# Building the score stacks of three attention layers with DMAs through DRAM, in 64 array rows a head

**Profile.** One profiled execution on the slowest core, in us unless ns is written; L12 is line 12 of the kernel. 1 busy time (PEld: TensorE's weight loads), 2 busy tenths in 40 slices (PEclk: granted clock), 3 DMA queues, 4 the chain that ended last, 5 costly groups with the idle time before them and its releaser, 6 DMA issues.

```text
span 4187.5 us, 55674 instructions
## 1 busy us (share of the span) xinstructions
PE 3611.4 (86%) x17962; PEld 1891.5 (45%) x17962; DVE 2472.0 (59%) x4878; ACT 1497.1 (36%) x2793; POOL 72.4 (2%) x68
## 2 busy tenths in 40 slices
PE   5798998899889888889978989888988888988898
PEld 3434555334443455533444344543445345554344
DVE  4655466755565646665556465667465835566845
ACT  0275411362137531146114643124512455212541
POOL 0000000000000000000000000000000000000000
PEclk7799898899889988899978999789997999979999
DMA  3000000000000000000000000000000000000000
GB/s 99 1 8 7 2 3 14 31 2 6 29 2 7 7 1 16 1 31 2 6 29 2 7 7 1 16 1 31 2 6 29 2 11 3 1 16 1 31 1 8
DMA packets 38077, 49.67 MB, mean 12 GB/s; under 512 B 23438, under 2 KB 28314, under 8 KB 36378
## 3 DMA queue, kind: packets, MB, share of 16 engines
q0 software_dynamic: 6656, 28.31, 2.1%
q1 hardware_dynamic: 31130, 17.65, 1.6%
HBM read 40.97 MB, written 4.98 MB: 11 GB/s over the span
## 4 chain that ended last, share of the span: by engine, by line
PE 66%; DVE 19%; issue 8%; ACT 5%; DMA 1%; DVEq 0%; SPq 0%; ACTq 0%
PE bank L1133 66%; DVE mx L882 3%; ACT stacks L616 2%; ACT probs L628 2%; DVE mx L879 1%; DVE stat L733 1%; DVE stat L735 1%; DVE stat L737 1%; DVE osum L830 1%; DVE Vp L868 1%; ACT stacks L612 1%; DMA x<-in_L_attn_X 1%; DVE osum L834 1%; DVE xc L743 1%; DVE wsp L815 0%
## 5 line engine op out<-in xcount | busy, mean ns | idle before, releaser
L1133 PE MATMUL bank<-stacks 128*128 128x512 bf16 (+3 forms) x3072 | 817.5, 368 | 128.9 <-DVE mx L882 42.7
L628 ACT ACTIVATE probs<-bank 128x512 f32<-128x512 f32 (+3 forms) x1536 | 738.8, 551 | 251.1 <-PE bank L1133 248.8
L882 DVE TENSOR_REDUCE mx<-bank 128x2 f32<-128x1024 f32 x512 | 601.1, 1220 | 157.7 <-PE bank L1133 156.0
L1133 PEld LDWEIGHTS bank<-stacks 128*128 128x128 bf16 x3072 | 279.0, 100 | 774.5 <-ACT probs L628 368.2
L585 ACT ACTIVATE osum<-bank 128x512 f32<-128x512 f32 x296 | 176.6, 597 | 923.8 <-PE bank L1133 922.7
L1133 PE MATMUL bank<-probs,Vp 128*32 128x512 f32 (+3 forms) x3072 | 369.4, 553 | 1.5 <-ACT probs L628 1.5
L1133 PE MATMUL bank<-h,window 128*128 128x512 f32 x640 | 343.7, 623 | 3.5 <-DVE osum L830 3.5
L1133 PE MATMUL bank<-probs,stackb 128*64 128x256 bf16 (+1 forms) x2304 | 299.4, 333 | 34.6 <-DVE Vp L868 33.0
L1133 PE MATMUL bank<-osum,window 128*128 128x512 f32 x576 | 311.1, 628 | 10.1 <-DVE osum L839 10.1
L830 DVE SCALAR_TENSOR_TENSOR osum<-osum,bank 128x512 f32<-128x512 f32 x296 | 202.1, 683 | 144.9 <-ACT osum L585 143.7
L839 DVE SCALAR_TENSOR_TENSOR osum<-osum,bank 128x512 f32<-128x512 f32 x296 | 203.6, 688 | 140.7 <-PE bank L1133 123.2
(11 more groups left out here) (211 smaller groups left out, 4175.5 us busy)
## 6 DMA issues: line engine op xcount, KB each, us to landing
window<-in_L_ffn_w POOLq DMA_DIRECT2D x12, 1024.0 KB, 7.1
window<-in_L_ffn_ew POOLq DMA_DIRECT2D x12, 512.0 KB, 6.7
window<-in_L_ffn_w POOLq DMA_DIRECT2D x12, 256.0 KB, 4.0
stacks<-in_constants SPq DMA_DIRECT2D x1, 3072.0 KB
x<-in_L_attn_X SPq DMA_DIRECT2D x9, 256.0 KB, 2.6
out_dram<-osum SPq DMA_DIRECT2D x128, 16.0 KB
stacks<-out_dram SPq DMA_DIRECT2D x8, 256.0 KB, 2.6
window<-in_L_ffn_e_win POOLq DMA_DIRECT2D x4, 512.0 KB, 5.7
```

The source lines that it names most:

```text
L628: run(z.probs[:, 4 * (n % 2) + c, q], B[(4 * n + c) % 3][:, q], ACT.Exp, scale=cfg["scale"]).then_inc(*act.tell("prob"))
L882: v.tensor_reduce(z.mx[:, qt - 1:qt + 1, u], z.bank[:, n % 4 - 1:n % 4 + 1, :], AX_X, ALU.max).then_inc(*dve.tell("bank_read"))
L1133: return t_eng.matmul(out, lhsT, rhs, start=start, stop=stop, **kw)
```

**Timings so far.**

| | before |
|---|---|
| time, median of 3 (lowest to highest) | 4191.12 us (4179.98 to 4191.91) |
| span of the profiled execution (no other time was recorded for it) | 4187.5 us |
| PE busy | 3611.4 us, 86% |
| PEld busy | 1891.5 us, 45% |
| DVE busy | 2472.0 us, 59% |
| ACT busy | 1497.1 us, 36% |
| POOL busy | 72.4 us, 2% |
| the chain that ended last | PE 66%, DVE 19%, issue 8%, ACT 5%, DMA 1% |
| ACT L616, key stacks to SBUF | 384 times, 280.0 us |
| ACT L612, query stacks to SBUF | 192 times, 116.7 us |
| DVE L868, values of the chunk attention moved to their places | 128 copies of 287 ns on average |

**Task.**

```python
# L1 attention: one projection q is query, key and value; heads are cut by a plain reshape
q = jnp.einsum('bse,oe->bso', x, wq) + bq
qh = q.reshape(HEADS, b, s, hd)            # a "head" holds 32 tokens of all 16 feature groups
attn = jax.nn.softmax(jnp.einsum('hbqd,hbkd->hbqk', qh, qh) / math.sqrt(emb), axis=-1)
# L1 dense path: causal
scores = jnp.einsum('bqhd,bkhd->bhqk', q, k) / np.sqrt(hd)
scores = jnp.where(causal, scores, jnp.finfo(scores.dtype).min)
# L3 attention: full
scores = jnp.einsum('bhsd,bhtd->bhst', q, k) / jnp.sqrt(jnp.asarray(D, x.dtype))
w = jax.nn.softmax(scores, axis=-1)
o = jnp.einsum('bhst,bhtd->bhsd', w, v)
```

**Change tried.** The parts of queries and keys are written to DRAM by DMA, six slots a feature, and read back into stacks in which a head owns 64 partitions: even heads 0 to 63, odd heads 64 to 127. A score product reads 48 of them (50 with the maxima) and keys are kept once. Heads alternate in the first pass. The chunk attention (L1) sends its projection through DRAM first, which puts its heads in the order of the others, so that its values come from four transposes. The causal mask is added by VectorE as it takes the maxima, and GpSimd zeroes the future in the probabilities. The turns are written out instead of looped, so waits compare with constants. Constants that are no longer used go.

```diff
--- before.py
+++ after.py
...
-PRODUCTS = ((0, 0), (0, 1), (1, 0), (0, 2), (2, 0), (1, 1))
+SLOTS = 6
+Q_RUNS = ((0, 3, 0), (3, 2, 1), (5, 1, 2))
+K_RUNS = ((0, 3), (3, 2), (5, 1))
...
-def run_turn(stream, first, when, turn):
-    when.turn = turn
-    second = stream(1, When(turn))
-    while advance(first, 1):
-        advance(second, 1)
-    when = When(turn + 1)
-    first = stream(0, when)
-    for _ in range(LAG):
-        advance(first, 1)
-        advance(second, 1)
-    assert not advance(second)
-    return first, when
...
+def run_turns(stream, first):
+    for turn in range(TURNS):
+        second = stream(1, turn)
+        while advance(first, 1):
+            advance(second, 1)
+        if turn + 1 < TURNS:
+            first = stream(0, turn + 1)
+            for _ in range(LAG):
+                advance(first, 1)
+                advance(second, 1)
+        else:
+            advance(second)
+        assert not advance(second)
...
-        upperb = sb("upperb", [P, P], BF16)
-        lowerb = sb("lowerb", [P, P], BF16)
+        upperb = sb("upperb", [P, S], BF16)
+        onesb = sb("onesb", [2, UNITS // 2, S], BF16)
         selb = sb("selb", [P, 8, P], BF16)
...
-            z.Q, z.K = z.stacks[:, 0], (z.stacks[:, 1], z.stacks[:, 2])
+            z.Q, z.K = z.stacks[:, 0], z.stacks[:, 1]
...
+            z.rows_dram = [nc.dram_tensor(f"rows_dram_{i}_{side}", (P, SLOTS, S), BF16).ap() for side in range(2)]
+            z.chunk_dram = nc.dram_tensor(f"chunk_dram_{i}", (P, S), F32).ap()
...
             return slice(P * kt if causal else 0, S)
-        def q_stack(z, u):
-            return z.Q[:, u // 2, :]
-        def k_stack(z, u):
-            return z.K[u % 2][:, u // 2, :]
+        def q_stack(z, u, rows):
+            return z.Q[64 * (u % 2):64 * (u % 2) + rows, u // 2, :]
+        def k_stack(z, u, rows):
+            return z.K[64 * (u % 2):64 * (u % 2) + rows, u // 2, :]
...
+                def raise_stacks(cfg):
+                    if cfg["chunk"]:
+                        sp_eng.wait_ge(sems["qsent"], sp.next("qsent"))
+                        dma(z.chunk_dram, z.qsent[:]).then_inc(*sp.tell("ostaged", 16))
+                        sp_eng.wait_ge(sems["ostaged"], sp.next("ostaged", 16))
+                        for d in range(HD):
+                            dma(z.qback[d:P:HD, :].rearrange("c (j t) -> c j t", t=32),
+                                z.chunk_dram.rearrange("(j d) (c t) -> d c j t", d=HD, t=32)[d]).then_inc(*sp.tell("oback", 16))
+                        yield from idle(RELAY)
+                    yield from idle(SPLITTING)
+                    sides = 1 if cfg["chunk"] else 2
+                    for side in range(2):
+                        if side < sides:
+                            sp_eng.wait_ge(sems["split"], sp.next("split"))
+                        parts, rows = z.parts[:, side % sides], z.rows_dram[side]
+                        if side == 0:
+                            for slot, n, part in Q_RUNS:
+                                dma(rows[:, slot:slot + n, :],
+                                    parts[:, part:part + 1, :].broadcast_to([P, n, S])).then_inc(*sp.tell("qrows", 16))
+                            for odd in range(2):
+                                dma(z.K[64 * odd + STACK:64 * odd + ROWS, :, :], onesb[:]).then_inc(*sp.tell("raised", 16))
+                        else:
+                            for slot, n in K_RUNS:
+                                dma(rows[:, slot:slot + n, :], parts[:, 0:n, :]).then_inc(*sp.tell("krows", 16))
+                    for side, (rows, stack) in enumerate((("qrows", z.Q), ("krows", z.K))):
+                        sp_eng.wait_ge(sems[rows], sp.next(rows, 48))
+                        source = z.rows_dram[side].rearrange("(g o d) s n -> o (d s) g n", o=2, d=HD)
+                        for odd in range(2):
+                            dma(stack[64 * odd:64 * odd + STACK, :, :], source[odd]).then_inc(*sp.tell("raised", 16))
+                    yield from idle(STACKING)
...
+                def cut_future(z, count, n):
+                    pool_eng.wait_ge(z.sems["prob"], count.at("prob", 4 * GROUPS * NT + 4 * n + 4))
+                    kt = n % NT
+                    diagonal = z.probs[:, 4 * (n % 2):4 * (n % 2) + 4, P * kt:P * kt + P]
+                    pool_eng.affine_select(diagonal, diagonal, [[0, 4], [1, P]], ALU.is_ge, never, base=0,
+                                           channel_multiplier=-1).then_inc(*count.tell("cut"))
+                never = pool_eng.to_reg(0.0)
                 for z, count in zip(Z, pool):
+                    for n in range(GROUPS * NT):
+                        cut_future(z, count, n)
...
-                    sides = 1 if cfg["chunk"] else 2
-                    for side in range(sides):
+                    if cfg["chunk"]:
                         act_eng.wait_ge(sems["proj"], act.next("proj"))
-                        bias = cfg["bq"] if side == 0 else cfg["bk"]
-                        run(z.parts[:, side, 0, :], B[side], ACT.Identity,
-                            **({} if bias is None else {"bias": bias})).then_inc(*act.tell("part1"))
-                    yield from idle(SPLITTING)
-                    for n in range(UNITS):
-                        pair, side = divmod(n, 2)
-                        if cfg["chunk"]:
-                            def unit_pair(stack):
-                                return stack.rearrange("p c (j t) -> p j c t", t=32)[:, 2 * pair:2 * pair + 2]
-                            src = B[n % 4].rearrange("p (j c t) -> p j c t", j=2, t=32)
-                        else:
-                            def unit_pair(stack):
-                                return stack[:, pair, :]
-                            src = B[n % 4]
-                        act_eng.wait_ge(sems["raised"], act.next("raised"))
-                        if side == 0:
-                            run(unit_pair(z.Q), src, ACT.Copy).then_inc(*act.tell("stacked"))
-                        else:
-                            for odd in range(2):
-                                run(unit_pair(z.K[odd]), src, ACT.Identity, scale=C["own"][:, odd:odd + 1],
-                                    bias=C["carry"][:, odd:odd + 1]).then_inc(*act.tell("stacked"))
-                            yield
+                        run(z.qsent, B[0], ACT.Identity, bias=cfg["bq"]).then_inc(*act.tell("qsent"))
+                        yield from idle(RELAY)
+                        act_eng.wait_ge(sems["oback"], act.next("oback", 16 * HD))
+                        run(z.parts[:, 0, 0, :], z.qback, ACT.Copy).then_inc(*act.tell("part1"))
+                    else:
+                        for side in range(2):
+                            act_eng.wait_ge(sems["proj"], act.next("proj"))
+                            bias = cfg["bq"] if side == 0 else cfg["bk"]
+                            run(z.parts[:, side, 0, :], B[side], ACT.Identity,
+                                **({} if bias is None else {"bias": bias})).then_inc(*act.tell("part1"))
...
                     chunk, causal = cfg["chunk"], cfg["causal"]
                     sides = 1 if chunk else 2
+                    if chunk:
+                        yield from idle(RELAY)
+                        v.wait_ge(sems["oback"], dve.next("oback", 16 * HD))
                     for side in range(sides):
                         bias = cfg["bq"] if side == 0 else cfg["bk"]
                         part, rest = z.parts[:, side], z.residue[:, side, :]
                         v.wait_ge(sems["part1"], dve.next("part1"))
-                        if bias is None:
+                        if chunk:
+                            tt(rest, z.qback, part[:, 0, :], ALU.subtract).then_inc(*dve.tell())
+                        elif bias is None:
                             tt(rest, B[side], part[:, 0, :], ALU.subtract).then_inc(*dve.tell())
                         else:
                             stt(rest, B[side], bias, part[:, 0, :], ALU.add, ALU.subtract).then_inc(*dve.tell())
                         v.wait_ge(*dve.own())
                         v.tensor_copy(part[:, 1, :], rest).then_inc(*dve.tell())
                         v.wait_ge(*dve.own())
-                        tt(part[:, 2, :], rest, part[:, 1, :], ALU.subtract).then_inc(*dve.tell())
+                        tt(part[:, 2, :], rest, part[:, 1, :], ALU.subtract).then_inc(*dve.tell("split"))
                     yield
                     v.wait_ge(sems["vtm"], dve.next("vtm"))
-                    if chunk:
-                        vt = B[2].rearrange("p (i k j d) -> p i k j d", i=NT, k=NT, j=4)
-                        vd = z.Vp[:, :, :, :].rearrange("p k (i c) w -> p k i c w", c=4)
-                        for c in range(4):
-                            for j in range(4):
-                                v.tensor_copy(
```

(140 more changed lines are left out.)

50 lines of the change are left out of this document (22 added, 28 removed).

**Outcome.** Slower: a run takes 2.9% more time than it did.

The changed kernel takes 4310.72 us (median of 4 runs, 4291.16 to 4318.33), against 4191.51 us of the kernel before in the same comparison: a ratio of 1.029, with a 95% interval from 1.025 to 1.032. It is slower, where a gain of 371 us had been forecast.

The account below looks back on a forecast made before the run. The prediction took TensorE to bound the kernel: 4191 - 340 - 60 (copies and register waits) - 75 + 96 + 30, about 3840 us, set at 3820 since removed copies also end TensorE waits; range 3600 to 4040 us.

Parts of the forecast that it names:

- That TensorE bounds the kernel: Whole kernel: TensorE holds most of the chain of waits and is busy for 86% of the span.
- That two thirds of the 509 us of removed products, 340 us, would show: TensorE: of 509 us of stacking and causal-mask products removed, near 340 us shows, as the chain is two thirds TensorE.
- That few array rows cost nothing: Score products: no cost of fewer rows was counted; alternating array halves entered only as an overlap gain of about 75 us.
- That the overlap of heads brings a step from 2.83 us to what VectorE needs: Second-pass steps: falls to two maxima, 2 x 1.22 us; over half of 384 steps, about 75 us gained.
- That transfers of 16 us an attention would show for only 4 us: Stack transfers through DRAM: the other stream's steps hide nearly all; 4 us for each of 24 attentions, 96 us.
- That masks, cuts and the chunk relay cost about 30 us beyond cover: Maxima with added mask, GpSimd cuts before value products, chunk attention's relay: together perhaps 30 us not hidden.
- The strongest way to a slower kernel: TensorE waits for stacks; all transfers, relay and cuts show, 584 us against 509: 4270 us; chance of slower 0.09.

**Why the prediction was wrong.**

**The main cause.** The change is slower because its stack transfers collide with small DMAs that were there before: those that carry minus the maxima through DRAM. TensorE waited 226.5 us for them where it had waited 13.0 us. The change itself had cut the steps between the split and the first score pass from eight to four. With eight again, which moves the two apart, this wait was 86.4 us, the one for the stacks fell from 45.8 us to nothing, and the kernel took 4131.8 us instead of 4310.7, 1.6% less than the kernel before. The second cause is the clock: a score product on 48 or 50 array rows instead of 128 brings down TensorE's granted clock, from 0.889 to 0.779 on the mean. With products on all 128 rows again and nothing else changed the kernel took 4225.0 us, clock 0.838. With both undone it took 4085.6 us. So the two explain 225 of the 491 us between the forecast and the measured time. The other 266 us stay with both undone; 75 us of them are the gain from overlap that was forecast and that products on all rows cannot have.

**That TensorE bounds the kernel** was right: 86% busy, and most of the chain.

**That two thirds of the 509 us of removed products, 340 us, would show** was the step that failed by size. It took a product's duration as fixed. TensorE's busy time fell by only 229.5 us, and its idle time rose by 355.6 us. In the trace the engine was busy at half clock for 1346 us where it had been for 759, which at half speed is about 294 us more, by this count. Even with the collision gone and all rows in use, busy time was 3324.3 us of 4077.4, 287 us less than before, idle time 177 us more, and the clock 0.849: a gain of 108 us where this step alone had counted 340. Of the idle time, 67 us more are waits for the maxima's DMAs (80.1 instead of 13.0 us) and 31.5 us waits for the chunk relay. That the removed products had covered such waits fits this, but no run separates it, nor what holds the clock under 0.889 in that version.

**That few array rows cost nothing** was not said but assumed; the rows entered the sum only as a gain from overlap, 75 us. That was the second step that failed. In the kernel before, score products on the 64 rows of their own head, a change that drops only products with zeros, cost 421 us: 4609.7 us, clock 0.812, with TensorE busy 88% of the time. In one stretch of 108 us it was 97% busy at a clock of 0.55.

**That the overlap of heads brings a step from 2.83 us to what VectorE needs** was right. Eight score products took 1.48 us instead of 1.90, and the step was about 2.4 us. The gain was then paid back in the second passes that have no first pass beside them: there a step went, in the stretch compared, from 2.40 to 3.69 us, with TensorE 94% busy both times and the clock down from 1.00 to 0.64.

**That transfers of 16 us an attention would show for only 4 us** was right for what it counted. TensorE waited 45.8 us for the stacks, where 96 us were allowed. What failed is what it left out: the maxima's DMAs stood at nothing in the sum. The other stream's relay of the maxima is cut in two by the twelve stack DMAs, which SyncE issues in program order: the second half left 9 us after the first, and TensorE could start 9 us after that. Moving the relay to ScalarE's queue lowered the wait to 154.4 us and the time to 4204.8 us; of these, 86.4 us stay also when the relay and the stack DMAs are four steps apart, and the other 68 us come with the stack DMAs whichever queue is used.

**That masks, cuts and the chunk relay cost about 30 us beyond cover** was low, but small: TensorE waited 21.9 us for the cuts and 32.2 us for the relay, 54 us. What the written-out turns gave was not measured by itself; the share of "issue" in the chain went from 8% to 3%.

**The strongest way to a slower kernel**, all transfers bare for 4270 us, had the sign and nearly the time, by a mechanism that was not the one: the stacks were nearly hidden, the maxima were not. That the time is close is luck.

**What to carry to other kernels.**

When large DMAs are added to a queue, look first at the small ones already on it, and at the step at which each is issued: a relay in 16 KB pieces that had cost 13.0 us in all became the longest wait, and the one constant that sets the steps between, four or eight, was worth 179 us. Products with zeros can be what keeps TensorE's clock up: before contracting over fewer rows, try that slicing alone on the kernel as it is. Time taken off a busy TensorE is not the sum of the durations that leave, because the clock of what stays can move: read the granted clock with every comparison of busy time.

**What the runs showed of the hardware that was not expected.**

- TensorE's clock can fall while the engine is as busy as before. On 64 rows instead of 128 in the score products, the granted clock was 0.55 over 108 us with TensorE 97% busy, and the mean went from 0.889 to 0.812. Putting back all 128 rows raised it from 0.779 to 0.838, and from 0.792 to 0.849 in the version with eight steps.
- Few rows do not always lower it: where products of the two halves overlapped in pairs, with 48 and 50 rows each, the clock was 1.00 with TensorE 94% busy.
- Removing some 186 us of waits for DMAs (226.5 to 86.4 us, and 45.8 us to none) raised the mean clock by 0.013 only.
- Products of the two array halves do overlap: eight products of 512 columns in 1.48 us instead of 1.90. The Trainium skill, "TensorE: Matmul & The Clock Gate", section "Part 3: Packing small matmuls — row/col tiling", says that matmuls in different row groups run at once; the trace agrees: of the eight, six start in three pairs 3 to 4 ns apart, and two start alone.
- A second hardware queue does not give a small DMA a free way: 16 KB transfers on ScalarE's queue took 5.1 and 6.6 us while the other stream's stack DMAs, 1.5 MB written and 1.5 MB read back, were issued on SyncE's. From issue to what followed that is 5.7 and 7.5 us; on SyncE's queue, apart from the stack DMAs, it was 3.3 and 3.6 us.
